# Attention with contextual positions, one core: one table projection for two heads, keys projected and split earlier, running sums scanned and rounded in halves

## The diff under test

The position tables of both heads of a pair are projected together, straight from `raw`, by a block-diagonal `steps`: 8 matmuls of 128 columns a pair in place of 16 of 64 (the trace shows each of these full-precision matmuls as two instructions). The projections of the next pair are laid out anew over the four slots (before: none in slot 1, two queries in 2, two keys and a table in 3, two values and a table in the next pair's slot 0; after: one query in 1, one query and both tables in 2, two keys in 3, two values in 0), and the second of a slot is made at chunk 2 in place of 3. ScalarE copies the second projection out ahead of the table expansion. On VectorE the second difference of a slot (`low(1)`) stands ahead of the copies in place of behind four of them and two maxima; the two parts of the maxima of tiles 2 and 3 stand singly between the copies. The first scan and the rounding are made in two halves of the free dimension each. GpSimd's third and fourth fractions wait for other copies than before.

```diff
-    USES = [("q", 0), ("q", 1), ("k", 0), ("k", 1), ("E", 0), ("v", 0), ("v", 1), ("E", 1)]
+    USES = [("q", 0), ("q", 1), ("E", 0), ("E", 1), ("k", 0), ("k", 1), ("v", 0), ("v", 1)]
     Q_PLACED, PAIR_PLACED = 4 * 16, 12 * 16
     PJ = len(USES)
-    SHARE = {2: range(0, 2), 3: range(2, 5), 0: range(5, 8)}
+    SHARE = {1: range(0, 1), 2: range(1, 4), 3: range(4, 6), 0: range(6, 8)}
+    LOWS = {0: 0, 1: 1, 4: 2, 5: 3}
+    HALVES = [slice(0, 2 * WP), slice(2 * WP, 4 * WP)]
...
-        sp.wait_ge(lo_set, 4 * n + i + 1)
+        sp.wait_ge(lo_set, 4 * n + LOWS[i] + 1)
...
         else:
-            h = half
-            for tokens in range(2):
-                pe.wait_ge(placed[tokens], PAIR_PLACED * n + Q_PLACED)
-            for t in range(8):
-                last = pe.matmul(m.pM[:, t * PTS:(t + 1) * PTS], m.qs[pp][h][:, t * 128:(t + 1) * 128].bitcast(FP32),
-                                 m.steps[:, :], start=True, stop=True)
+            for t in range(4):
+                last = pe.matmul(m.pM[:, t * 128:(t + 1) * 128], m.raw[half][:, t * 128:(t + 1) * 128], m.steps[:, :],
+                                 start=True, stop=True)
...
     def act_round(act, g):
-        act.wait_ge(C_ready, g + 1)
         ge(act, T_ready, g)
-        act.activation(m.U[:, :], m.C[:, :], ACT.Copy, bias=MAGIC).then_inc(U_ready, 1)
+        for half in (1, 0):
+            act.wait_ge(C_ready, 2 * g + 2 - half)
+            act.activation(m.U[:, HALVES[half]], m.C[:, HALVES[half]], ACT.Copy, bias=MAGIC).then_inc(U_ready, 1)
...
         if t >= 2:
-            gp.wait_ge(moved, 6 * g + (2 if t == 2 else 4))
+            gp.wait_ge(moved, 6 * g + 2 * t - 3)
         gp.tensor_tensor(wX[:, t, 0:W], T[:, t, :], C[:, t, 0:W], ALU.subtract).then_inc(w_made, 1)
+        if t >= 2:
+            gp.wait_ge(moved, 6 * g + 2 * t - 2)
         gp.tensor_tensor(vX[:, t, 0:W - 1], C[:, t, 1:W], T[:, t, 0:W - 1], ALU.subtract).then_inc(v_made, 1)
...
-        dve.tensor_tensor_scan(m.C[:, ::-1], m.gates[s % 2][:, ::-1], m.cap[:, ::-1], 0.0, ALU.add, ALU.max).then_inc(C_ready, 1)
+        for half in (1, 0):
+            cols = HALVES[half]
+            dve.tensor_tensor_scan(m.C[:, cols][:, ::-1], m.gates[s % 2][:, cols][:, ::-1], m.cap[:, cols][:, ::-1], 0.0,
+                                   ALU.add, ALU.max).then_inc(C_ready, 1)
...
-        target = half + (1 if off in (2, 3) else 0)
+        target = half + (0 if off == 0 else 1)
...
-    PROJECT_AT = (0, 3, 6)
+    PROJECT_AT = (0, 2, 6)
...
             if mid:
                 act_bytes(act, mid[0])
+            project(1)
+            if mid:
                 act_table(act, *mid)
             exp(5)
-            project(1)
             exp(6)
...
             low(0)
             if mid:
                 dve_bits(dve, mid[0])
-                dve_move(dve, mid[0], 5)
-                dve_move(dve, mid[0], 4)
-            top(2)
+            low(1)
+            move(5)
+            top(2, 0)
+            move(4)
+            top(2, 1)
+            move(3)
+            top(3, 0)
+            move(2)
+            top(3, 1)
+            move(1)
+            move(0)
             if mid:
-                dve_move(dve, mid[0], 3)
-                dve_move(dve, mid[0], 2)
-            top(3)
-            low(1)
-            if mid:
-                dve_move(dve, mid[0], 1)
-                dve_move(dve, mid[0], 0)
                 dve_products(dve, mid[0])
...
-        self.tbl = [two(f"tbl{p}", [128, CHUNKS, PTS]) for p in range(2)]
-        self.steps = sb("steps", [128, PTS])
+        self.tbl = two("tbl", [128, CHUNKS, 2, PTS])
+        self.steps = sb("steps", [128, 2 * PTS])
...
-            link(dve.tensor_scalar(m.steps[:, :], diff, float(DH) ** 0.5, None, ALU.mult))
+            link(dve.memset(m.steps[:, :], 0.0))
+            for h in range(2):
+                rows, cols = slice(h * DH, (h + 1) * DH), slice(h * PTS, (h + 1) * PTS)
+                link(dve.tensor_scalar(m.steps[rows, cols], diff[rows, :], float(DH) ** 0.5, None, ALU.mult))
```

More of the change, by code:

```diff
@@ L368, in act_scores @@
         if t == 0:
-            ge(act, C_ready, g - 1)
+            ge(act, C_ready, 2 * (g - 1))
             ge(act, logits_ready, (g - 3) * CHUNKS)
@@ L399, in act_table @@
         act.activation(X[:, :, 0:W].rearrange("p t (r u) -> p t r u", u=PTS),
-                       m.tbl[pp][h][:, rows, :].unsqueeze(2).broadcast_to([128, NB, W // PTS, PTS]), ACT.Copy).then_inc(X_set, 1)
-        act.activation(vX[:, :, W - 1], m.tbl[pp][h][:, rows, 0], ACT.Copy).then_inc(E0_set, 1)
+                       m.tbl[pp][:, rows, h, :].unsqueeze(2).broadcast_to([128, NB, W // PTS, PTS]), ACT.Copy).then_inc(X_set, 1)
+        act.activation(vX[:, :, W - 1], m.tbl[pp][:, rows, h, 0], ACT.Copy).then_inc(E0_set, 1)
     def act_project(act, n, pp, i):
@@ L416, in act_project @@
         else:
-            last = act.activation(m.tbl[pp][half][:, :, :], m.pM[:, :].rearrange("p (t d) -> p t d", t=8), ACT.Copy)
+            t = half * 4
+            last = act.activation(m.tbl[pp][:, t:t + 4, :, :], m.pM[:, :].rearrange("p (t h d) -> p t h d", t=4, h=2), ACT.Copy)
         last.then_inc(proj_set, 1)
@@ L453, in dve_travel, with dve_top @@
         ge(dve, covered, g)
-        dve.tensor_tensor_scan(m.C[:, ::-1], m.gates[s % 2][:, ::-1], m.cap[:, ::-1], 0.0, ALU.add, ALU.max).then_inc(C_ready, 1)
+        for half in (1, 0):
+            cols = HALVES[half]
+            dve.tensor_tensor_scan(m.C[:, cols][:, ::-1], m.gates[s % 2][:, cols][:, ::-1], m.cap[:, cols][:, ::-1], 0.0,
+                                   ALU.add, ALU.max).then_inc(C_ready, 1)
     def dve_covered(dve, g):
-        dve.wait_ge(C_ready, g + 1)
+        dve.wait_ge(C_ready, 2 * (g + 1))
         ge(dve, covered, g)
         dve.tensor_tensor(consts["most"][:, :], consts["most"][:, :], C[:, :, 0], ALU.max).then_inc(covered, 1)
-    def dve_top(dve, g, s, t):
+    def dve_top(dve, g, s, t, halves=(0, 1)):
         sl = m.pS[(s * NB + t) % 2]
[L465 to L468, removed]
+        if 0 in halves:
+            dve.wait_ge(S_ready, g * NB + t + 1)
+            dve.reduce_max(m.fmax[s % 2][:, t:t + 1], sl[:, 0:512], AX)
+        if 1 in halves:
+            dve.wait_ge(S_read, g * NB + t + 1)
+            dve.reduce_max(m.fmax[s % 2][:, NB + t:NB + t + 1], sl[:, 512:FAR], AX).then_inc(S_max, 1)
     def dve_guard(dve, g):
-        dve.wait_ge(U_ready, g + 1)
+        dve.wait_ge(U_ready, 2 * (g + 1))
         ge(dve, v_made, NB * g)
@@ L584, in uses_before @@
         ahead = 0
-        for off in (0, 2, 3):
+        for off in range(4):
             if off <= s % UP:
@@ L588, in uses_before @@
                 ahead += len(uses) if off < s % UP else sum(1 for k in range(len(uses)) if PROJECT_AT[k] < c)
-        total = PJ * (2 * it + s // UP) + 5 + ahead
+        total = PJ * (2 * it + s // UP) + 6 + ahead
         if isinstance(it, int):
@@ L595, in _ @@
     def _(pe):
-        for i in range(5):
+        for i in range(6):
             pe_project(pe, 0, 0, i, 0, 1)
@@ L679, in _ @@
     def _(dve):
-        for i in range(4):
+        for i in LOWS:
             dve_low(dve, 0, i)
@@ L688, in low, with top, move @@
                     dve_low(dve, pj[0], pj[2][k])
-            def top(t):
+            def top(t, *halves):
                 if front:
-                    dve_top(dve, *front, t)
+                    dve_top(dve, *front, t, halves or (0, 1))
+            def move(bit):
+                if mid:
+                    dve_move(dve, mid[0], bit)
             before = unit(it, s, g, 2)
```

## The program it belongs to

```python
def _cope(q, sim, pos_emb):                      # T_MAX = 64
    G = sigmoid(sim)
    P = flip(cumsum(flip(G, -1), -1), -1)
    P = minimum(P, T_MAX - 1)
    E = einsum('bnc,ct->bnt', q, pos_emb)
    E_ceil, E_floor = E[ceil(P)], E[floor(P)]    # take_along_axis
    w = P - floor(P)
    return w * E_ceil + (1.0 - w) * E_floor

q, k, v = heads(x @ Wq), heads(x @ Wkv[:, :inner]), heads(x @ Wkv[:, inner:])
sim = einsum('bid,bjd->bij', q, k) * scale
sim = sim + _cope(q, sim, pos_emb)
attn = softmax(sim)
out = einsum('bij,bjd->bid', attn, v)            # then Wout, and the experts
```

## Baseline

| | value |
|---|---|
| median of 3 runs | 3307.29 us (3305.83 to 3307.79) |
| profiled execution, its own time and its span | 3309.63 us, 3307.9 us |
| mean granted TensorE clock | 0.971 of full speed |
| busy over the span | TensorE 93%, VectorE 85%, ScalarE 53%, GpSimd 21% |
| busy from 1500 to 2000 us of the span | TensorE 482.4, VectorE 459.8, ScalarE 293.0, GpSimd 99.3 of 500 us; granted clock 0.98 |
| one ScalarE copy of a projection out of PSUM (128x512), to `raw` and to `hi` | 0.59 and 0.60 us |
| first and last start of the table expansion (`act_table`) | 126.5 us, 2831.5 us |

### Profiler output for the unedited kernel

One profiled execution on the slowest core, in us unless ns is written; L12 is line 12 of the kernel. 1 busy time (PEld: TensorE's weight loads), 2 busy tenths in 40 slices (PEclk: granted clock), 3 DMA queues, 4 the chain that ended last, 5 costly groups with the idle time before them and its releaser, 6 DMA issues. The chain is left out here.

```text
span 3307.9 us, 49769 instructions
## 1 busy us (share of the span) xinstructions
PE 3078.2 (93%) x12210; PEld 1898.4 (57%) x12210; DVE 2825.0 (85%) x5435; ACT 1765.1 (53%) x3606; POOL 691.3 (21%) x1160
## 2 busy tenths in 40 slices
PE   4699999999999999999999999999999999589998
PEld 3465665666555555565656555665655665355554
DVE  5599899999999999999999999999999999456666
ACT  1365555556555555565555555655565555223332
POOL 0122211112221121122211212222121212133333
PEclk7799999999999999999999999999999999899999
DMA  3422222222222222222222222222222211144343
GB/s 123 127 77 62 56 57 62 63 62 63 62 61 62 63 62 63 55 58 55 63 62 63 62 63 62 61 57 56 62 56 56 62 45 33 34 101 110 108 104 65
DMA packets 187254, 221.61 MB, mean 67 GB/s; under 512 B 21144, under 2 KB 123680, under 8 KB 182432
## 3 DMA queue, kind: packets, MB, share of 16 engines
q1 hardware_dynamic: 185504, 215.49, 25.6%
q0 software_dynamic: 1536, 4.20, 0.3%
HBM read 93.25 MB, written 25.69 MB: 36 GB/s over the span
## 5 line engine op out<-in xcount | busy, mean ns | idle before, releaser
L362 PE MATMUL n_pO<-n_pr,n_va 128*65 128x512 f32 x2048 | 1071.1, 605 | 41.0 <-ACT n_oraw L436 24.7
L430 ACT ACTIVATE n_pr<-n_pT 128x512 f32<-128x512 f32 x1024 | 607.2, 594 | 559.5 <-PE n_pT L348 432.7
L344 PE MATMUL n_pT<-n_qs,n_ks 128*128 128x512 f32 x1536 | 781.4, 590 | 0.0
L445 POOL TENSOR_TENSOR n_wX<-n_T,n_C 128x192 f32<-128x192 f32 x512 | 289.1, 565 | 2214.4 <-DVE n_T L475 1503.0
L325 PE MATMUL n_pS<-n_ks,n_qs 128*128 128x512 f32 x2048 | 588.9, 410 | 76.4 <-DMA n_ks<-n_lo 58.4
L344 PEld LDWEIGHTS n_pT<-n_qs,n_ks 128*128 128x128 f32 x1536 | 291.8, 193 | 385.2 <-issue 360.3
L325 PEld LDWEIGHTS n_pS<-n_ks,n_qs 128*128 128x128 f32 x2048 | 373.2, 194 | 158.4 <-issue 91.0
L492 DVE COPY_PREDICATED n_X<-n_low_bits,n_X 128x752 f32<-128x752 uint8 (+2 forms) x384 | 412.3, 1074 | 37.0
L362 PEld LDWEIGHTS n_pO<-n_pr,n_va 128*65 128x65 f32 x2048 | 266.0, 137 | 270.9 <-issue 126.5
L492 DVE COPY_PREDICATED n_X<-n_high_bits,n_X 128x640 f32<-128x640 uint8 (+2 forms) x384 | 374.9, 976 | 21.5 <-DVE n_low_bits L482 3.6
L466 DVE TENSOR_REDUCE n_fmax<-n_pS 128x1 f32<-128x512 f32 x512 | 347.7, 679 | 36.6 <-PE n_pS L325 36.5
(11 more groups left out here) (134 smaller groups left out, 3961.6 us busy)
## 6 DMA issues: line engine op xcount, KB each, us to landing
n_hTb<-hT_scratch SPq DMA_DIRECT2D x32, 1024.0 KB, 4.9
n_ks<-n_hi SPq DMA_DIRECT2D x256, 128.0 KB, 2.4
n_ks<-n_lo SPq DMA_DIRECT2D x256, 128.0 KB, 2.4
n_qs<-n_hi SPq DMA_DIRECT2D x128, 128.0 KB, 2.3
n_qs<-n_lo SPq DMA_DIRECT2D x128, 128.0 KB, 2.4
attnT_scratch<-n_oraw SPq DMA_DIRECT2D x128, 128.0 KB
aT<-attnT_scratch SPq DMA_DIRECT2D x32, 512.0 KB, 4.5
rc<-recip_scratch SPq DMA_DIRECT2D x64, 256.0 KB, 8.4
```

Of the source, the lines that this page charges most:

```text
L344: pe.matmul(bank[:, 0:IW], ks[:, c * 128:(c + 1) * 128], m.qs[pp][h][:, part * IW:(part + 1) * IW], start=(j == 0), stop=False)
L362: pe.matmul(m.pO[0:DH + 1, 0:IW], m.va[pp][:, c, h, :], m.pr[c % RING][:, 0:IW], start=(c == 0), stop=(c == CHUNKS - 1)).then_inc(pv_done, 1)
L430: act.activation(m.pr[c % RING][:, 0:IW], m.pT[c % 2][:, 0:IW], ACT.Exp).then_inc(exp_done, 1)
L445: gp.tensor_tensor(wX[:, t, 0:W], T[:, t, :], C[:, t, 0:W], ALU.subtract).then_inc(w_made, 1)
```

## A guess before measuring

TensorE was taken to bound the attention loop: key wait and tables, 1.9 us a pair each, together 3.8, over 32 pairs 120 us; VectorE lets about two thirds survive, 80 us, hence 3227 us, range 3190 to 3272.

## Timing with the edit

Change in run time: -2.2%.

The changed kernel took 3234.26 us (median of 4 runs, 3233.07 to 3236.45) against 3307.54 us for the kernel before: a ratio of 0.978, 95% interval 0.9763 to 0.9797, so 73 us less.

What follows compares the result with a forecast made beforehand.

Steps and rivals of the forecast that it cites:

- faster: Outcome forecast for the whole kernel: less time than the kernel before, chance 0.9; within 0.2% 0.04, slower 0.06.
- TensorE bounds the loop: Attention loop: TensorE, busy 482 of every 500 us, sets the time; VectorE follows closely with 460 busy.
- The merged tables save 1.9 us a pair, about 60 us: Table matmuls on TensorE: width is nearly free, so half the number saves about 47 us in 25 pairs, 1.9 a pair.
- The stall for the keys is worth 1.9 us a pair, 63 us: TensorE's scores wait once a pair for placing the last key part; an earlier second difference removes 1.9 us a pair.
- VectorE's floor falls little: VectorE in the loop: about 0.14 us per parted copy pair, two a unit, most of 0.26 us rounding wait, less 0.1.
- ScalarE's early copy might delay the exponentials: ScalarE's key copy ahead of table and fifth exponential: TensorE waits 1.2 us longer a unit, losing 154 us, about 3340 us.

## Looking back

### Why the prediction was right in its time and wrong in its reasons

The prediction was 3227 us with a range of 3190 to 3272; 3234.26 us lies 7 us from its middle. The forecast of "faster" and the size came true. Most of the steps did not, and their errors cancelled, so that the closeness is luck.

**Main cause.** VectorE sets the pace of the attention loop, in the kernel before with the exception of one unit in eight, which waits for late keys. What shortened the kernel is VectorE's time for a unit, together with the earlier keys, which end a wait of TensorE and the fall of its clock behind it. With only the order of copies and maxima put back (and the waits of GpSimd that go with it), the changed kernel had a ratio of 0.9897 to the kernel before where the change has 0.978, 39 us of the 73. With the whole scan and rounding put back it had 0.9811, 10 us. With both, 0.994, and the earlier keys alone in the kernel before gave 0.9933, 22 us. So from the kernel before: about 22 us by the keys, then 53 by VectorE's order and halves; the merged tables and the new places of the projections gained about 6 us in the loop and lost 8 at its start.

**"TensorE bounds the loop": wrong.** It was read from busy shares, 482 us of 500 against 460. With every table matmul made twice, TensorE's busy time rose from 486.1 to 492.2 us in 500 and the kernel took 3239.96 us, 2 us more by ratio, within the interval. The starts of VectorE's scans would have told it: before the change, a unit (one head and 512 rows) in which VectorE makes two differences took 21.31 us and one without 20.11. The Trainium skill, in "Perfetto Trace Analysis", section "Tensor Engine Instruction (MATMUL, LD_WEIGHTS)", says that a TensorE instruction's end in the profile is estimated and not measured. That a busy share of 97% left room for more work fits this, but no run here shows how far the ends are off.

**"The merged tables save 1.9 us a pair, about 60 us": the size on the engine right, the worth wrong.** In 2100 us TensorE's table time fell from 94.7 to 52.7 us, but doubled again it cost 2 us, within the noise. So half of the 120 us that the prediction took off TensorE's path gained next to nothing.

**"The stall for the keys is worth 1.9 us a pair, 63 us": the mechanism right, its size wrong.** The difference on which the last key part waits was made earlier on VectorE and the stall vanished, as told. Alone in the kernel before it gained 22 us, since VectorE, which sets the pace, waited for scores for 18.1 us between 500 and 2600 us, while TensorE's wait for the keys was 47.2: most of the stall never reached VectorE. And what reached it was mostly not the stall but the clock behind it, which the prediction did not have: after 1.9 us without matmuls the granted clock fell to 0.50 for some 3 us in most pairs. Where it did, the unit took 22.56 to 22.62 us; in the two between 500 and 2600 us where it stayed at 1.00, 20.98 and 20.99, and with the earlier keys 20.88. In the changed kernel the same step is worth more: with the difference put back behind the maxima it took 54 us more, and VectorE's wait for those maxima went from none to 19.5 us in that stretch. There the unit went from 20.02 us to 21.8 where the clock held and to 23.4 where it fell, so the stall itself now costs 1.8 us where it cost 0.1. That a faster VectorE has less slack to absorb the stall would explain this, but is not shown; the runs show only that the two parts don't add.

**"VectorE's floor falls little": wrong in what it is, near in size.** The prediction took the gap of 0.14 us between adjacent copies, two a unit, and most of the 0.26 us wait for the rounding less 0.1: at most 0.44 us a unit, 56 us. It used this as the brake on TensorE's gain. It is the main gain: 53 us by the runs. Measured from start to start, the copies and maxima fell by 0.34 us (8.48 to 8.14), and scan to guard by 0.14 (2.68 to 2.54). The Trainium skill, in "VectorE: DVE Perf Modes", section "Rules for kernel authors", advises to minimise the number of operations and not the semaphores in chained operations. Here the number didn't fall (it rose by a scan), and putting a maximum that doesn't depend on the copies between two dependent ones was worth 39 us, with the waits of GpSimd that go with it; the measurement decides for this kernel.

**"ScalarE's early copy might delay the exponentials": the waits grew, but far less than feared.** The waits of TensorE (PEld is its weight loads) for an exponential, in the kernel before and in the changed one, 500 to 2600 us:

```profile
PEld n_pO L362 <- ACT n_pr L430: 27.0, 59, 1.1
...
PE n_pO L362 <- ACT n_pr L430: 3.3, 12, 0.5
```

```profile
PEld n_pO L361 <- ACT n_pr L431: 87.9, 144, 1.9
...
PE n_pO L361 <- ACT n_pr L431: 34.3, 65, 1.5
```

Those of the weight loads rose by 61 us in the window, those of the matmuls by 31 (loads run beside matmuls). The feared 1.2 us in each of the window's 102 units would have been 122. With the tables doubled the matmuls waited only 11.0 us for exponentials in the same time, so part of the 34.3 is room that TensorE had; no run put ScalarE's order back alone.

**Not foreseen: a later start, 8 us.** The first pair's keys are now projected behind both tables, as the new places of the projections have it. The first scores, in the kernel before and in the changed one:

```profile
113.45 3.53 PE L325 MATMUL n_pS<-n_ks,n_qs 128*128 128x512 f32 x8 [3.29 <-DMA n_ks<-n_lo]
```

```profile
121.33 2.04 PE L324 MATMUL n_pS<-n_ks,n_qs 128*128 128x512 f32 x4 [7.48 <-DMA n_ks<-n_lo]
```

Between 98 and 106 us the granted clock was 1.00 before (the 2.4 GHz level) and 0.50 after (1.2 GHz), so the same projection of keys took 1.98 us before and 3.78 after. The two tables ahead of it took 5.5 us (98.16 to 103.69). This is read from the traces; no run put the old order of the start back alone.

### What to carry to other kernels

When two engines are over 90% busy, measure from start to start of one instruction per unit on each, and see with which engine's work the unit's length varies, before a saving is priced. A saving on one engine and a wait that it feeds to the other don't add: price each with the other in place and absent. When an engine waits, look at the granted clock behind the wait too: here the fall that followed cost more than the wait. On a full engine, put independent work between dependent instructions, and price the order by start-to-start distances, not by the durations of single instructions.

### What was not expected of the hardware

- The same wait for the keys, 1.94 and 1.92 us, left the granted clock at 1.00 once and was followed by 0.50 the other time; the second unit was 1.6 us longer (22.56 for 20.98). With the difference put back in the changed kernel it is 1.6 us again (23.4 for 21.8).
- A copy that depends on the copy before it starts about 0.14 us after its end (13.6 us in 98 units). With a maximum between them the wait is covered and slightly more: 0.34 us a unit for two parted pairs, where the gaps make 0.28. Where the rest comes from, the traces don't say.
- VectorE stops for about 2.6 us once in eight units, at the turn of the loop, in both kernels (31.5 us in 12 turns in the changed one, with nothing that the profile shows to wait for). In the kernel before it hid the key stall of every second pair.
- Two scans of 386 elements take 947 ns each by their rows, but 1.81 us together, against 1.76 for one of 772: the price of halving was 0.05 us, not the 0.13 of the summed durations.
